# Two stage ends of a recurrence, attention and expert kernel: unread matmuls, an early bias, the router inside the norm, stores on two queues

## The diff under test

There are four parts. First, TensorE issues unread 128x512 matmuls: 26 ahead of the wait for the reciprocal, and 10 behind the output projection of either layer; inside the second norms the two unread matmuls ahead of the variance are kept for chunks 0 and 1 only. Second, the gated bias is added into `xT` ahead, by ScalarE in the recurrence and by GpSimd in attention, and the residual becomes one VectorE operation that reads the projection from PSUM; ScalarE's scaling goes away. Third, the router product of a chunk is issued inside the norm, one step behind its spread. Fourth, the last head's pieces 2 and 3 are stored by ScalarE's queue.

```diff
+LAST_BY_ACT = [2, 3]
...
+        def store_chunks(eng, h, chunks):
+            for j in chunks:
+                eng.dma_start(attnT[h * HD:(h + 1) * HD, j * C:(j + 1) * C], o_sb[32 * j:32 * j + HD, h % 2, :]).then_inc(o_stored[h % 2], 16)
...
+                def store_last(h):
+                    sp.wait_ge(o_copied, h + 2)
+                    sp.dma_start(sums[h * HD:(h + 1) * HD, :], o_sb[HD:128:32, h % 2, :]).then_inc(o_stored[h % 2], 16)
+                    store_chunks(sp, h, [j for j in range(NC) if j not in LAST_BY_ACT])
...
-                store_head(NH - 1)
+                store_last(NH - 1)
...
 # TensorE, norm
-                    if first:
+                    if first and not (routed is not None and c >= 2):
                         busy(psum[:, 4 + c, 128:C], 2)
...
+                def logits(n):
+                    route(routed, n - NC * first)
+
+                if routed is None:
+                    ln_steps(first, len(sources), (var, 2), (spread_rstd, 3), (mean, 0))
+                else:
+                    ln_steps(first, len(sources), (var, 2), (spread_rstd, 3), (mean, 0), (logits, 4))
+                    logits(NC * first + NC - 1)
...
 # TensorE, ssm_out
+                busy(psum[:, 7, :], 10)
...
 # TensorE, attention_out
+                busy(psum[:, 4, :], 26)
                 pe.wait_ge(inv_ready, 1)
...
                     mm(psum[:, 4 + c, :], mat("WoT"), chunk(attnT, c), start=True, stop=True).then_inc(proj_ps, 1)
+                busy(psum[:, 0, :], 10)
...
 # ScalarE, ssm_scan; its ssm_out and attention_out are removed
+                    if n == NS + 4:
+                        act.wait_ge(mod_ready, 2)
+                        f(xT[:], xT[:], ACT.Identity, bias=gated_w2b[:]).then_inc(x_biased, 1)
...
 # ScalarE, attention
                 keep(NH - 1)
+                act.wait_ge(o_copied, 1 + NH)
+                store_chunks(act, NH - 1, LAST_BY_ACT)
...
 # GpSimd, attention
+                g.tensor_scalar(xT[:], xT[:], gated_bo[:], None, ALU.add).then_inc(x_biased, 1)
...
 # VectorE, norm
+                def residual(c):
+                    at = 4 * added + c
+                    dve.wait_ge(proj_ps, NC * added + c + 1)
+                    dve.wait_ge(x_biased, added + 1)
+                    v.scalar_tensor_tensor(chunk(xT, c), psum[:, at, :], modc(added, GA), chunk(xT, c),
+                                           ALU.mult, ALU.add).then_inc(ln_in_ready, 1)
+
                 def centre(n):
                     c = n % NC
+                    if added is not None and c + 2 < NC:
+                        residual(c + 2)
...
+                if added is not None:
+                    residual(0)
+                    residual(1)
...
-            def residual(done):
-                for c in range(NC):
-                    dve.wait_ge(proj_o_ready, done + c + 1)
-                    v.tensor_tensor(chunk(xT, c), chunk(xT, c), proj_o[:, c % 2, :], ALU.add).then_inc(ln_in_ready, 1)
```

More of the change, by code:

```diff
@@ L428, in build @@
         proj_ps = sem("proj_ps")
-        proj_o_ready = sem("proj_o_ready")
+        x_biased = sem("x_biased")
         qk_ps, qk_raw, rot_ps = sem("qk_ps"), sem("qk_raw"), sem("rot_ps")
@@ L650, in busy, with layer_norms @@
                     mm(space.rearrange("p (a b) -> p a b", b=128), ident_b[:], wide, start=True, stop=True, skip_group_check=True)
-            def layer_norms(first, *sources):
+            def layer_norms(first, *sources, routed=None):
                 def mean(n):
@@ L687, in spread_rstd @@
                     i.then_inc(ln_bc_ready, 1)
-                ln_steps(first, len(sources), (var, 2), (spread_rstd, 3), (mean, 0))
+                def logits(n):
[5 more added lines that the diff above has]
+                    logits(NC * first + NC - 1)
             def ssm_inputs():
@@ L752, in ssm_out, with route @@
                     mm(psum[:, c, :], mat("w2"), chunk(yvT, c), start=True, stop=True).then_inc(proj_ps, 1)
[L754 to L759, removed]
+                busy(psum[:, 7, :], 10)
+            def route(layer, c):
+                done = (1 + 2 * layer) * NC
+                if c == 0:
+                    pe.wait_ge(router_loaded, 48)
+                    pe.wait_ge(constants_ready, 4)
+                pe.wait_ge(normed_ready, done + c + 1)
+                for t in range(TPC * c, TPC * (c + 1)):
                     i = mm(psum[:, 4, t * NE:(t + 1) * NE], normT[:, t * 128:(t + 1) * 128], router_w[layer],
                            start=True, stop=True)
-                i.then_inc(logits_ready, 1)
+                if c == NC - 1:
+                    i.then_inc(logits_ready, 1)
             def attention_inputs():
@@ L1007, in _ @@
             ssm_out()
-            layer_norms(2, xT)
-            route(0, NC)
+            layer_norms(2, xT, routed=0)
             place(0)
@@ L1016, in _ @@
             attention_out()
-            layer_norms(4, xT)
-            route(1, 3 * NC)
+            layer_norms(4, xT, routed=1)
             place(1)
@@ L1105, in ssm_scan @@
                         decay(n)
-            def ssm_out():
-                act.wait_ge(mod_ready, 2)
-                for c in range(NC):
[L1110 to L1114, removed]
+                    if n == NS + 4:
+                        act.wait_ge(mod_ready, 2)
+                        f(xT[:], xT[:], ACT.Identity, bias=gated_w2b[:]).then_inc(x_biased, 1)
             def route(layer):
@@ L1272, in _ @@
             ssm_scan()
-            ssm_out()
             layer_norms(2, (normT, modc(0, CB), modc(0, SB), normed_ready))
@@ L1282, in _ @@
             attention()
-            attention_out()
             layer_norms(4, (normT, modc(1, CB), modc(1, SB), normed_ready))
@@ L1475, in modulation, with layer_norms @@
                 v.tensor_tensor(gated_w2b[:], col("w2_b"), modc(0, GA), ALU.mult).then_inc(mod_ready, 1)
-            def layer_norms(first, *sources):
+            def layer_norms(first, *sources, added=None):
+                def residual(c):
[4 more added lines that the diff above has]
+                                           ALU.mult, ALU.add).then_inc(ln_in_ready, 1)
                 def centre(n):
                     c = n % NC
+                    if added is not None and c + 2 < NC:
+                        residual(c + 2)
                     dve.wait_ge(ln_mean_ready, n + 1)
@@ L1867, in _ @@
             ssm_scan()
-            residual(0)
-            layer_norms(2, xT)
+            layer_norms(2, xT, added=0)
             place(0)
@@ L1877, in _ @@
             attention()
-            residual(NC)
-            layer_norms(4, xT)
+            layer_norms(4, xT, added=1)
             place(1)
```

## What the kernel has to compute

```python
h = layernorm(x) * (1 + ca) + sa
x = x + ga * recurrence(h)            # ends in  (y * v) @ w2_w + w2_b
h = layernorm(x) * (1 + cb) + sb
x = x + gb * experts(h)               # softmax(h @ Wr + br), top-2, capacity
...
h = layernorm(x) * (1 + ca) + sa
x = x + ga * attention(h)             # ends in  softmax(q k) v @ Wo.T + bo
h = layernorm(x) * (1 + cb) + sb
x = x + gb * experts(h)               # softmax(h @ router_w.T), top-2
```

## The kernel as it stood

| what | us |
|---|---|
| median of three runs | 1296.83 |
| profiled execution, its own time | 1294.54 |
| span of its trace | 1292.7 |
| TensorE busy | 1131.5 (88%) |
| VectorE busy | 891.1 (69%) |
| ScalarE busy | 794.4 (61%) |
| end of the last head's values to the start of the `WoT` product | 1105.2 to 1118.8 |
| `WoT` product in layer 1 to the end of the router product | 1118.8 to 1147.8 |
| `w2` product in layer 0 to the end of the router product | 182.3 to 209.8 |

### Profiler output for the unedited kernel

One profiled execution on the slowest core, in us unless ns is written; L12 is line 12 of the kernel. 1 busy time (PEld: TensorE's weight loads), 2 busy tenths in 40 slices (PEclk: granted clock), 3 DMA queues, 4 the chain that ended last, 5 costly groups with the idle time before them and its releaser, 6 DMA issues.

```text
span 1292.7 us, 21070 instructions
## 1 busy us (share of the span) xinstructions
PE 1131.5 (88%) x7700; PEld 540.5 (42%) x7700; DVE 891.1 (69%) x1564; ACT 794.4 (61%) x1174; POOL 317.5 (25%) x311
## 2 busy tenths in 40 slices
PE   7656777887986999999999999999999999678885
PEld 5322226787853123333333333333333321367875
DVE  3599975572058898888988888888888870352223
ACT  3743322465453048888888889888888889331222
POOL 0088850477526000000000000000000000105772
PEclk8879998898988569999999999999999999788998
DMA  2056502486543300011100111101111000025885
GB/s 98 17 182 215 180 16 74 135 255 197 171 144 103 106 25 18 20 35 36 36 23 14 36 36 35 31 8 34 36 35 31 2 4 3 3 66 166 260 258 176
DMA packets 60023, 107.26 MB, mean 83 GB/s; under 512 B 10273, under 2 KB 24737, under 8 KB 59537
## 3 DMA queue, kind: packets, MB, share of 16 engines
q1 hardware_dynamic: 54576, 94.32, 23.2%
q0 software_dynamic: 4992, 10.23, 3.0%
q10 hardware_dynamic: 352, 1.38, 0.3%
HBM read 92.52 MB, written 13.07 MB: 82 GB/s over the span
## 4 chain that ended last, share of the span: by engine, by line
PE 57%; DVE 11%; issue 9%; DMA 8%; ACT 7%; POOL 6%; SPq 1%; ACTq 0%; DVEq 0%; POOLq 0%
PE psum L846 16%; PE psum L837 15%; PE psum L824 12%; ACT probs L1179 5%; DMA x_got<-xtok_dram,get_row 4%; POOL y_dram L1419 3%; POOL x_got L1412 2%; PE psum L685 2%; PE psum L950 2%; PE psum L663 2%; PE psum L961 1%; DVE ssm_h L1563 1%; PE psum L676 1%; DVE first_max L1848 1%; PE psum L940 1%
## 5 line engine op out<-in xcount | busy, mean ns | idle before, releaser
L1179 ACT ACTIVATE probs<-psum 128x1024 f32<-128x1024 f32 x512 | 496.0, 1024 | 49.8 <-PE psum L837 49.5
L1848 DVE TENSOR_REDUCE tile_max<-psum 128x1 f32<-128x512 f32 x720 | 466.7, 686 | 67.1 <-PE psum L824 61.5
L824 PE MATMUL psum<-k_stack,q_stack 64*128 64x512 bf16 x1014 | 354.0, 396 | 4.1 <-DVE tile_max L1848 1.9
L837 PE MATMUL psum<-q_stack,k_stack 64*128 64x512 bf16 x1024 | 283.7, 380 | 4.3 <-ACT probs L1179 1.2
L846 PE MATMUL psum<-probs,v_head 128*32 128x512 f32 x2048 | 272.7, 605 | 0.6 <-ACT probs L1179 0.6
L824 PEld LDWEIGHTS psum<-k_stack,q_stack 64*128 64x128 bf16 x1014 | 92.0, 94 | 285.4 <-DVE tile_max L1848 122.6
L1386 POOL TENSOR_TENSOR max_parts<-row_max,no_shift 128x8 bf16<-128x8 f32 x32 | 6.4, 200 | 624.9 <-DVE row_max L1833 624.9
L837 PE MATMUL psum<-q_stack,k_ext 64*128 64x512 bf16 x512 | 144.3, 378 | 0.0
L837 PE MATMUL psum<-q_stack,ln_xc 64*128 64x512 bf16 x512 | 136.8, 376 | 0.0
L1171 ACT ACTIVATE ln_xn<-psum 128x512 f32<-128x512 f32 x120 | 71.6, 597 | 76.5 <-PE psum L824 66.8
L1412 POOL DMA_INDIRECT x_got<-xtok_dram,get_row x78 | 79.2, 1016 | 110.2 <-issue 61.7
(11 more groups left out here) (272 smaller groups left out, 1283.6 us busy)
## 6 DMA issues: line engine op xcount, KB each, us to landing
w1r<-w SPq DMA_DIRECT2D x78, 256.0 KB
w2r<-w SPq DMA_DIRECT2D x78, 256.0 KB
ssm_b<-bc_dram SPq DMA_DIRECT2D x32, 512.0 KB, 4.3
k_stack<-k_dram SPq DMA_DIRECT2D x60, 120.0 KB
y_in<-y_dram SPq DMA_DIRECT2D x16, 256.0 KB, 4.8
q_stack<-q_dram SPq DMA_DIRECT2D x32, 96.0 KB
bc_p<-bc_dram SPq DMA_DIRECT2D x5, 512.0 KB, 5.6
k_stack<-k_dram SPq DMA_DIRECT2D x30, 80.0 KB
```

The lines of the kernel that those rows point to most:

```text
L824: mm(bank, q_stack[side_rows(side), u, 0, at:at + 128], k_stack[side_rows(side), u, keys:keys + C], start=True, stop=True).then_inc(s1_ps, 1)
L837: return mm(psum[:, 2 * slot + side, :], k[side_rows(side), kt * 128:(kt + 1) * 128], q_stack[side_rows(side), u, part, at:at + C], start= ...
L1179: f(probs[:, kt % 4, hf * HALF:(hf + 1) * HALF], banks(2 * slot, 2), ACT.Exp, scale=SCALE).then_inc(p_ready, 1)
L1848: v.tensor_reduce(top, bank, AX.X, ALU.max).then_inc(s1_read, 1)
```

## Timing with the edit

The kernel now needs 1.2% less time.

The kernel after took 1288.54 us in the median of nine runs (1280.55 to 1291.58), the kernel before 1301.88 us in the median of nine (1290.96 to 1310.76). The ratio is 0.9883, with a 95% interval of 0.9851 to 0.9915. At a before of 1301.9 us that is a gain of 15.2 us, between 11.1 and 19.4 us; the medians themselves lie 13.3 us apart.

A forecast was written before the change was run, and what follows sets the result against it. The prediction took a serial chain, with TensorE partly at reduced clock after idling, as the bound. Gains of 4.1, 3.0 and 9.5 us sum to 16.6, less 2 for hops: 1296.8 - 14.5 = 1282.3 us, range 1276 to 1291.

The forecast's parts named there:

- End of attention: Last head's values to output projection: two serial store issues leave the queue, 1.3 us; full-clock reciprocal spread, 2.8 us; together 4.1 us.
- The stall of the fourth addition: Residual between projection and centring: last addition took 3.83 us, others 0.69; new operation expected without stall, 3.1 us a layer.
- The clock of the norms: Second norms: at full TensorE clock 4.7 us go in layer 1 and 3.0 us in layer 0, 7.7 us.
- The 10 unread matmuls behind the projections: Behind either layer's output projection: the means wait 2.3 us for them, leaving the residual a net gain of 1.5 us a layer.
- The router product inside the norm: Three quarters of the 3.49 us router product move inside, but the last chunk finishes late: 0.9 us a layer.
- The early bias in slack: Gated bias added into `xT` ahead, in recurrence and attention: claimed to lie in slack, with no time term.

## Afterwards

### Why the prediction came out right, and where its reasons did not

The change took 1288.54 us against 1301.88 us, ratio 0.9883 (0.9851 to 0.9915), a gain of 15.2 us; 14.5 us had been forecast, at a base of 1296.8 us, which is a ratio of 0.9888. The main cause of the gain is the early bias, because it ends a stall of VectorE: with the bias added to `xT` ahead and the residual done in one operation, and nothing else of the change, the two stretches from the output projection to the router's logits fell from 27.65 and 29.24 us to 20.77 and 21.63 us, and the ratio was 0.9836 (0.979 to 0.9883).

- **End of attention, forecast 4.1 us (1.3 for the two store queues, 2.8 for the 26 unread matmuls): right as a sum, wrong in its parts.** From the last head's values to the output projection the kernel took 9.58 us instead of 13.47 us, a gain of 3.9 us; the spread of the reciprocal took 3.56 us instead of 6.24, at full clock. With the last head's stores on two queues and nothing else the stretch was 10.96 us, already 2.5 us less: the wait was 1.3 us shorter, and in that one profile the spread took 4.99 us. That leaves 1.4 us to the unread matmuls.
- **The stall of the fourth addition, forecast 3.1 us a layer directly: right as far as it went, and half of the truth.** In the kernel before, the fourth chunk's addition to `xT`, with both operands in SBUF, took 3.83 us while GpSimd converted a constant, and the other three took 0.69 us. The one-operation residual with one operand in PSUM took 0.75 us beside the same conversion. The Trainium skill, page "SBUF — State Buffer", section "Who interferes with whom", says that a VectorE instruction with two SBUF inputs contends with a GpSimd instruction that reads SBUF, that one with at most one SBUF input outside the two-port modes does not, and that the order of issue decides who blocks. The traces agree: the addition that began 0.78 us after a conversion of 4.07 us took 3.83 us and ended 0.54 us behind it, and the operation with its input in PSUM took 0.75 us beside a conversion of 3.60 us.
- **The clock of the norms, forecast 7.7 us and put down to the unread matmuls: the size was near, the cause was wrong.** This is the step that failed. With the unread matmuls and all the rest of the change the clock of the two stretches was 0.76 and 0.95 in one profile, 1.00 and 0.84 in another. What made TensorE idle for 3.96 us ahead of the first variance was the same stall, and the granted clock was 0.50 (1.2 GHz) for 10.2 us from its end in layer 1, and for 6.8 us from 1.1 us behind it in layer 0. When GpSimd's conversions of the kernel before merely waited for the fourth addition, with nothing else changed, the idle time was 0.81 us, the clock of the two stretches rose from 0.88 and 0.82 to 1.00 and 0.95, and they lost 6.5 and 7.1 us; the ratio was 0.9887 (0.9845 to 0.993). When the stall was left and TensorE filled it with 18 unread matmuls, the clock rose as far and the stretches lost 3.3 and 3.9 us. So about half of what the stall cost was clock.
- **The 10 unread matmuls behind the projections, forecast to cost 2.3 us and to pay for themselves: they only cost.** Added to a kernel with the early bias and the changed end of attention, they left the clock at 0.93 and 0.91 and made both stretches 2.4 us longer (22.16 and 22.48 us to 24.59 and 24.84 us). They stand ahead of the first means, which in the kernel before followed the projection without a wait; the wait was ahead of the first variance.
- **The router product inside the norm, forecast 0.9 us a layer: not found.** At full clock it was worth some 0.3 us, together with the two pairs of unread matmuls that the change leaves out of the norm. Without the 10 unread matmuls it came with a clock of 0.80 and 0.87 where the router behind the norm had 0.93 and 0.91, and with 24.19 and 22.47 us where that had 22.16 and 22.48 us; the ratios, 0.9829 and 0.982, are the same within their intervals. Over five profiles each, the clock was 0.76 to 0.87 in seven of ten norms with the router inside, and 0.91 or more in all ten with it behind a norm without the stall. That its short matmuls lower the clock was not tested by itself.
- **The early bias in slack: right.** From the first scan to the output projection of layer 0, where ScalarE adds the bias, both kernels took 109.04 us. In layer 1, where GpSimd adds it, the stretch from the logits of layer 0 to the last head's values took 895.36 and 894.82 us.

So that the sum came so near is luck in part, because two errors met: the stall was worth twice its term, and the parts that were to repair the clock in the norms gave nothing or took 2.4 us a layer back. An estimate from the parts agrees: 13.6 us (the stall ended by later conversions) to 14.5 us (by the early bias), less 4.8 us for the 10 unread matmuls of both layers, plus 3.9 us at the end of attention, is 12.7 to 13.6 us. The early bias and the changed end of attention without the other parts took 1277.89 us in the median, ratio 0.982 (0.9778 to 0.9863). Two profiles of the whole change had one norm at 0.95 or 1.00 and one below 0.85, in opposite layers; that, a start 4.65 us longer and a profiled execution of the kernel before that was 7.3 us below its median are why the profiles showed only 6.1 us of the gain.

What stays open: why with the whole change one execution's norm keeps its clock and the next one's does not, and why the expert stage of layer 0 took between 115.2 and 122.75 us with the same work.

### What to carry to other kernels

When one instruction of a group of equals takes several times as long (3.83 us against 0.69), look at what GpSimd does in the same microseconds before mending what follows: moving one wait of an engine off the critical path gave here what the whole change gave (ratios 0.9887 and 0.9883). A stall that left TensorE idle was paid twice here, by its length (3.2 and 3.3 us) and by the clock behind it (3.3 and 3.9 us), so end the stall first and fill it with unread matmuls only if it can't be ended. Unread matmuls belong where TensorE waits in any case, as the 26 at the end of attention, behind which the spread ran at 1.00; 10 of them ahead of work that was ready cost 2.4 us.

### What the runs showed of the hardware that was not expected

TensorE's clock fell although the engine was busy. In layer 0's norm of the kernel after it was busy for 3.22 of 3.30 us at 1.00, and right behind that the granted clock was 0.50 (1.2 GHz) for 9.60 us, with 9.48 us busy. In the second profile the same happened in layer 1: 5.42 of 5.50 us busy at 1.00, then 0.50 for 8.00 us with 7.88 us busy. Weight loads were nearly as long as the matmuls there (3.13 and 4.86 us ahead of the fall), and the matmuls mostly had 1, 8 or 128 columns. The lines of busy time by stage, of the first profile and of the second:

```profile
201.50:204.80 3.30, 3.22 (x30) 3.13 (x28) 1.55 (x4) 1.21 (x4) 0.00 (x0) 1.00 0.02 5
204.90:214.50 9.60, 9.48 (x45) 9.38 (x46) 1.74 (x5) 3.50 (x5) 0.00 (x0) 0.50 0.00 0
...
1125.00:1130.50 5.50, 5.42 (x44) 4.86 (x43) 2.24 (x5) 2.67 (x5) 0.00 (x0) 1.00 0.02 3
1130.60:1138.60 8.00, 7.88 (x39) 7.79 (x38) 1.46 (x3) 2.91 (x3) 0.00 (x0) 0.50 0.00 0
```

The Trainium skill, page "TensorE: Matmul & The Clock Gate", section "Why this matters for your kernels", advises against idle gaps of TensorE between bursts of matmuls. The 3.96 us of the kernel before in layer 1, with 0.50 right behind them, agree with it; the falls shown here came behind no such gap.

A single profile of such a stage says little: with the same kernel layer 0 took 27.72 us at 0.76 and then 22.63 us at 1.00.

In the first 30 us of the first profile of the kernel after the clock column can't be trusted: it shows 1.00 there as it does later, while the same 8 matmuls of a norm took 1.92 us at 27.93 us and 1.16 us from 32.10 us on, as two lines of its chain of waits show:

```profile
27.93 1.92 PE psum L695 x8
...
32.10 1.16 PE psum L695 x8
```

GpSimd loses in the collision too: its conversion took 4.07 us beside the additions and 3.60 us behind them, or beside the operation that reads PSUM.
